# A perceiver kernel: the low parts of the probabilities subtracted in two halves of 512 columns

## The chip, the core and the metric

The kernel runs on one core of one Trainium2 chip. The metric is the device time of one execution in microseconds (us), the median over runs. The engines are TensorE (PE; its weight loads are listed as PEld), VectorE (DVE), ScalarE (ACT), GpSimd (POOL) and SyncE (SP).

## What is computed

Two perceiver layers on x (8 sequences of 64 tokens, 128 features) with a context of 8 x 1601 x 96. Each layer is a cross attention (16 heads of 64), a self attention and a feed-forward part, each added to x after a layer norm. The change is in the cross attentions alone:

```python
def xattn(x, context, Wq, Wk, Wv, Wo, bo, mask):      # once per layer; layer 0 has a mask of keys
    q, k, v = heads(norm(x) @ Wq), heads(context @ Wk), heads(context @ Wv)
    attn = softmax(q @ k.T * 64 ** -0.5 (+ mask))     # 8 x 16 heads x 64 queries x 1601 keys
    return merge(attn @ v) @ Wo + bo
```

## The kernel before

The key and value weights are absorbed: queries are multiplied by the key weights first, so scores are taken against the raw context, and the value weights are applied after the sum over keys. For one sequence ("batch") there are ROWS = 16 x 64 = 1024 rows (head and query), kept as 8 blocks of 128. Keys go in chunks of 128 (the last one has 65). The second cross attention (x1) has 13 chunks, so 8 x 13 = 104 steps; the first (x0), with the inputs at hand, takes the branch with 4 chunks a batch, so 32 steps. Together 136 steps.

Precision near float32 comes from splitting each operand into a float16 high part and a float16 low part. A step g works on a score tile of chunk keys x 1024 rows:

- PE, `pe_scores`: three matmuls of 512 columns for each half of the tile (lines 336 to 338), for the step g + 2.
- ACT, `act_exp` (line 457): P32 = exp(scores), 1024 wide; then `act_high` (line 466): Ph = float16 copy of P32, 1024 wide.
- DVE, `dve_low` (line 508): Pl = P32 - Ph, 1024 wide, float16, the low part of the probabilities.
- PE, `pe_out`: for each of the 8 blocks three matmuls of 97 or 96 columns: Ph with the high context (line 351), Ph with the low context (353), Pl with the high context (355), summed in PSUM over the chunks of a batch.

P32, Ph, Pl and the scores are doubled by the parity of g. Semaphores of each attention count steps: `scores`, `exp`, `p_high`, `p_low`, `out`. A softmax needs the maximum of each row ahead of the scores; it is taken one batch ahead: PE writes products of a query block with a slice of keys into one of two spare PSUM banks (`pe_misc` "max", line 312), DVE reduces them (line 516). After the last of a batch, DVE rounds (lines 536, 542), PE transposes the maxima ("shift", line 320) and DVE writes them into the queries (line 521). Other work in the two spare banks is "rows" (transposes of finished outputs, lines 326 and 478) and in x0 "head" (transposes of later context, lines 584, 599, 600).

The order of all this is fixed by hand: a list of events for each step, which use the two spare banks in turn, so an event waits until the event two before it has been read. In a step PE takes scores half 0, event 0, scores half 1, event 1, output blocks 0 to 3, event 2, output blocks 4 to 7, further events. DVE takes events 0 and 1 of the step, then `dve_low` of the next step, then the other events. At the start of each batch `dve_norm` (lines 547, 552) divides the finished batch, ahead of the step's events; PE's first output matmul of the batch waits for it. After the last step PE takes the projection of all heads (`pe_heads_out`, line 390).

Line 508 has its like in the last part of the kernel, where the experts' hidden values are split the same way: line 1299 casts 512 float32 columns to float16 and line 1301 subtracts them, 512 wide.

Of the kernel before, what the change touches and what calls it, by code (L numbers as in the profile page):

```python
# [23 lines left out]
ALU = mybir.AluOpType  # L24
# [9 lines left out]
ROWS = HEADS * S  # L34
BLOCKS = ROWS // P
HALF = 512
# [74 lines left out]
def chunk(c):  # L111

    return c * P, min(P, KEYS - c * P)
# [9 lines left out]
def perceiver(nc, a, out):  # L123
    ctx = ExitStack()
    with ctx:
        def sb(name, shape, dt=F32):
            return ctx.enter_context(nc.sbuf_tensor(name, shape, dt))
# [3 lines left out]
        def sem(name):  # L131
            if name not in sems:
                sems[name] = ctx.enter_context(nc.semaphore(name))
            return sems[name]
# [10 lines left out]
        P32 = pool32[:, 0:2048]  # L145
        rowsO = pool32[:, 2048:2048 + BLOCKS * CD].rearrange("p (j d) -> p j d", j=BLOCKS)
        Ph = sb("Ph", [P, 2 * ROWS], F16)
        Pl = sb("Pl", [P, 2 * ROWS], F16)
# [153 lines left out]
        def pe_misc(pe, t, e):  # L302

            what, b, k = e
            o = t.bank(e)
            free, count = t.free(e)
            if count > 1:
                pe.wait_ge(free, count - 1)
            if what == "max":
                j, s = divmod(k, t.ns)  # L310
                k0, n = t.slices[s]
                ins = nc.tensor.matmul(o[:, 0:n], Qh[0:t.mrows, b * ROWS + j * P:b * ROWS + (j + 1) * P],  # L312
                                       ctxTh[0:t.mrows, b * KPAD + k0:b * KPAD + k0 + n],
                                       start=True, stop=t.mask != "full")
                if t.mask == "full":
                    ins = nc.tensor.matmul(o[:, 0:n], ch[:, H_IND:H_IND + P], maskb[:, k0:k0 + n],
                                           start=False, stop=True)
            elif what == "shift":
                pe.wait_ge(sem("max_ready"), t.layer * B + b + 1)
                ins = nc.tensor.transpose(o.bitcast(F16)[SHIFT:SHIFT + NSH, 0:P], m16[:, :], ident16)  # L320
            elif what == "head":
                ins = pe_head_T(pe, b, k, o)
            else:
                pe.wait_ge(t.sem("normed"), b + 1)
                for j in range(4):
                    ins = nc.tensor.transpose(o[0:CD, j * P:(j + 1) * P], rowsO[:, 4 * k + j, :], ident)  # L326
            ins.then_inc(t.written(e)[0], 1)

        def pe_scores(pe, t, g, half):

            b, i = divmod(g, t.n)
            k0, n = chunk(t.chunks[i])
            o = PS[0:n, g % 2 * ROWS + half * HALF:g % 2 * ROWS + (half + 1) * HALF]
            q = slice(b * ROWS + half * HALF, b * ROWS + (half + 1) * HALF)
            at = slice(b * KPAD + k0, b * KPAD + k0 + n)
            nc.tensor.matmul(o, ctxTh[0:t.krows, at], Qh[0:t.krows, q], start=True, stop=False)  # L336
            nc.tensor.matmul(o, ctxTh[0:CD, at], Ql[0:CD, q], start=False, stop=False)  # L337
            ins = nc.tensor.matmul(o, ctxTl[0:CD, at], Qh[0:CD, q], start=False, stop=t.mask != "full")  # L338
            if t.mask == "full":
                ins = nc.tensor.matmul(o, maskb[:, k0:k0 + n], ch[:, H_IND:H_IND + HALF], start=False, stop=True)  # L340
            return ins

        def pe_out(pe, t, g, blocks):

            b, i = divmod(g, t.n)
            _, n = chunk(t.chunks[i])
            at = b * (NCH * CPAD) + t.chunks[i] * CPAD
            for j in blocks:
                o = PO[:, j, 0:CD + 1]
                q = slice(g % 2 * ROWS + j * P, g % 2 * ROWS + (j + 1) * P)  # L350
                nc.tensor.matmul(o, Ph[0:n, q], ctxNh[0:n, at:at + CD + 1], start=(i == 0 and j % 4 == 0), stop=False,  # L351
                                 skip_group_check=True)
                nc.tensor.matmul(o[:, 0:CD], Ph[0:n, q], ctxNl[0:n, at:at + CD], start=False, stop=False,  # L353
                                 skip_group_check=True)
                ins = nc.tensor.matmul(o, Pl[0:n, q], ctxNh[0:n, at:at + CD + 1], start=False, stop=(i == t.n - 1),  # L355
                                       skip_group_check=True)
            return ins

        def pe_step(pe, t, g):

            b, i = divmod(g, t.n)
            events = t.events[g]
            ahead = g + 2
            if ahead < B * t.n:
                if i == t.n - 2:
                    pe.wait_ge(*t.free(("shift", b + 1, 0)))
                pe.wait_ge(t.sem("exp"), g + 1)
                pe_scores(pe, t, ahead, 0)
            for e in events[0:1]:
                pe_misc(pe, t, e)  # L370
            if ahead < B * t.n:
                pe_scores(pe, t, ahead, 1).then_inc(t.sem("scores"), 1)
            for e in events[1:2]:
                pe_misc(pe, t, e)
            pe.wait_ge(t.sem("p_high"), g + 1)
            pe.wait_ge(t.sem("p_low"), g + 1)
            if i == 0 and b:
                pe.wait_ge(t.sem("normed"), b)
            pe_out(pe, t, g, range(0, 4))
            for e in events[2:3]:  # L380
                pe_misc(pe, t, e)
            pe_out(pe, t, g, range(4, BLOCKS)).then_inc(t.sem("out"), 1)
            for e in events[3:]:
                pe_misc(pe, t, e)
# [34 lines left out]
        def pe_attention(pe, t):  # L419
            if t is att0:  # L420
                pe_absorb(pe, "w0", 1, (bank(2), bank(3)))
                pe.wait_ge(sem("abs"), 8)
                pe_heads(pe, t)
            pe_queries(pe, t)
            pe.wait_ge(sem("ql"), HEADS + (HEADS // 2 if t is att1 else 0))
            if t is att1:
                pe.wait_ge(sem("ql_act"), HEADS // 2)
                pe_busy(bank(0), 6)
            pe_misc(pe, t, ("shift", 0, 0))
            if t is att1:  # L430
                pe_busy(bank(0), 5)
            pe.wait_ge(*t.free(("shift", 0, 0)))
            for g in range(2):
                pe_scores(pe, t, g, 0)
                pe_scores(pe, t, g, 1).then_inc(t.sem("scores"), 1)
            if t is not att1:
                pe.wait_ge(sem("ctx_nl"), B)
            for g in range(B * t.n):
                pe_step(pe, t, g)
            ready = [slice(0, B - 2), slice(B - 2, B)]  # L440
            pe.wait_ge(*t.free(("rows", B - 2, 0)))
            pe.wait_ge(*t.free(("rows", B - 2, 1)))
            pe_heads_out(t, ready[0], range(HEADS))
            for half in range(2):
                pe_misc(pe, t, ("rows", B - 1, half))
            for half in range(2):
                pe.wait_ge(*t.free(("rows", B - 1, half)))
            pe_heads_out(t, ready[1], range(HEADS)).then_inc(sem("heads_p"), 1)

        def act_exp(act, t, g):  # L450

            _, n = chunk(t.chunks[g % t.n])
            at = slice(g % 2 * ROWS, (g % 2 + 1) * ROWS)
            act.wait_ge(t.sem("scores"), g + 1)
            if g >= 2:
                act.wait_ge(t.sem("p_low"), g - 1)
            nc.scalar.activation(P32[0:n, at], PS[0:n, at], ACT.Exp).then_inc(t.sem("exp"), 1)  # L457

        def act_high(act, t, g):
# [41 lines left out]
        def dve_low(dve, t, g):  # L501

            _, n = chunk(t.chunks[g % t.n])
            at = slice(g % 2 * ROWS, (g % 2 + 1) * ROWS)
            dve.wait_ge(t.sem("p_high"), g + 1)
            if g >= 2:
                dve.wait_ge(t.sem("out"), g - 1)
            nc.vector.tensor_tensor(Pl[0:n, at], P32[0:n, at], Ph[0:n, at], ALU.subtract).then_inc(t.sem("p_low"), 1)  # L508

        def dve_misc(dve, t, e):  # L510

# [66 lines left out]
        def pe_head_T(pe, k, g, o):  # L578

            if g == 0:  # L580
                pe.wait_ge(sem("ctx_nl"), k + B + 1)
            for part, src in enumerate((ctxNh, ctxNl)):
                for c in range(GROUP):
                    ins = nc.tensor.transpose(o.bitcast(F16)[0:CD, (part * GROUP + c) * P:(part * GROUP + c + 1) * P],
                                              src[:, bass.ds(k * (NCH * CPAD) + (g * GROUP + c) * CPAD, CD)], ident16)
            return ins
# [1048 lines left out]
```

## Time and profile before

| | |
|---|---|
| median of 3 runs | 724.6 us (724.42 to 725.94) |
| the profiled execution's own time | 722.19 us |
| its span, first to last instruction | 720.4 us, so 1.8 us lie around it |
| mean granted clock of PE | 0.981 of full speed |
| busy: PE, DVE, ACT, POOL | 90%, 74%, 57%, 11% of the span |
| first cross attention, from its first line 508 to its last | 69.7 to 178.5 us of the span |
| second cross attention, the same | 300.3 to 603.1 us |

In a row of the timeline the first number is the start in us from the span's start, the second the duration; "x3" means three instructions of one kind merged into one row. The bracket at the end gives the idle time of the engine ahead of it and what released it. A row of the chain of waits holds only start, duration, engine, tile and line.

### The profile page before, as it was taken

The page shows a single profiled execution, that of the slowest core. Times are in us where ns is not written, and L with a number is a line of the kernel's source. Part 1 is how long each engine was busy: PE and PEld are TensorE (multiplying, and loading weights), DVE is VectorE, ACT ScalarE, POOL GpSimd, SP SyncE. Part 2 cuts the span into 40 slices and gives each one's busy share as a digit, 9 for nine tenths or more (in the row PEclk, how much of TensorE's full clock was granted, in tenths as well). Part 3 has the DMA queues.
Part 4 walks back from the last instruction along what each step waited for, and adds up shares of the span by engine and source line. Part 5 has one row for each costly group of instructions (what it writes and reads, how often), then busy time and mean ns, then how long its engine had stood idle before and what let it go on. Part 6 is the DMA issues. An engine that isn't in the chain of part 4 may idle for free.

```text
span 720.4 us, 13888 instructions
## 1 busy us (share of the span) xinstructions
PE 646.4 (90%) x5785; PEld 400.7 (56%) x5785; DVE 534.5 (74%) x817; ACT 409.7 (57%) x503; POOL 78.4 (11%) x84
## 2 busy tenths in 40 slices
PE   3696899999999789898999999999999999988997
PEld 3442566667665444455666666665656666544332
DVE  3566987884346667799888989889898843277997
ACT  1353678778112406566767677776767883512553
POOL 2705800000000000000000000000000000740121
PEclk9898999999999799999999999999999999999999
DMA  9304300000230000000000000000000003500000
GB/s 226 62 1 119 79 2 1 2 1 3 71 80 1 0 1 0 1 1 2 2 1 2 1 2 1 2 2 1 2 1 2 2 1 83 183 0 1 1 1 15
DMA packets 25688, 17.24 MB, mean 24 GB/s; under 512 B 14084, under 2 KB 23556, under 8 KB 25604
## 3 DMA queue, kind: packets, MB, share of 16 engines
q1 hardware_dynamic: 25621, 16.30, 8.8%
q8 instruction: 48, 0.79, 0.5%
q14 instruction: 19, 0.16, 0.1%
HBM read 16.02 MB, written 0.26 MB: 23 GB/s over the span
## 4 chain that ended last, share of the span: by engine, by line
PE 59%; DVE 27%; issue 5%; ACT 5%; POOL 2%; DMA 1%; SPq 0%; DVEq 0%; ACTq 0%
DVE Pl L508 7%; PE PS L336 6%; PE PS L337 6%; PE PS L338 6%; PE PS L312 6%; PE PS L351 5%; PE PS L355 5%; PE PS L353 4%; PE PS L814 4%; DVE mx L516 3%; PE PS L390 3%; DVE Qh L521 2%; PE PS L326 2%; DVE rows L694 2%; DVE Ql L1301 2%
## 5 line engine op out<-in xcount | busy, mean ns | idle before, releaser
L508 DVE TENSOR_TENSOR Pl<-pool,Ph 128x1024 f16<-128x1024 f32 (+1 forms) x136 | 167.2, 1230 | 32.5 <-ACT Ph L466 31.8
L516 DVE TENSOR_REDUCE mx<-PS 128x1 f32<-128x401 f32 (+1 forms) x272 | 152.7, 581 | 38.4 <-PE PS L312 35.0
L457 ACT ACTIVATE pool<-PS 128x1024 f32<-128x1024 f32 (+1 forms) x136 | 139.0, 1022 | 63.5 <-PE PS L338 62.3
L466 ACT ACTIVATE Ph<-pool 128x1024 f16<-128x1024 f32 (+1 forms) x136 | 143.7, 1056 | 43.7 <-PE PS L355 42.6
L351 PE MATMUL PS<-ctxNh,Ph 128*128 128x97 f16 (+1 forms) x1088 | 157.1, 206 | 9.4 <-DVE pool L552 5.9
L355 PE MATMUL PS<-ctxNh,Pl 128*128 128x97 f16 (+1 forms) x1088 | 156.8, 207 | 0.0
L353 PE MATMUL PS<-ctxNl,Ph 128*128 128x96 f16 (+1 forms) x1088 | 156.4, 205 | 0.0
L351 PEld LDWEIGHTS PS<-ctxNh,Ph 128*128 128x128 f16 (+1 forms) x1088 | 105.8, 97 | 29.8 <-ACT Ph L466 10.5
L353 PEld LDWEIGHTS PS<-ctxNl,Ph 128*128 128x128 f16 (+1 forms) x1088 | 105.6, 97 | 12.8
L336 PE MATMUL PS<-Qh,ctxTh 104*128 104x512 f16 (+3 forms) x272 | 104.3, 383 | 1.5 <-DVE Qh L521 1.3
L355 PEld LDWEIGHTS PS<-ctxNh,Pl 128*128 128x128 f16 (+1 forms) x1088 | 105.6, 97 | 0.0
L337 PE MATMUL PS<-Ql,ctxTh 96*128 96x512 f16 (+1 forms) x272 | 104.0, 382 | 0.0
L338 PE MATMUL PS<-Qh,ctxTl 96*128 96x512 f16 (+1 forms) x272 | 103.2, 380 | 0.0
L312 PE MATMUL PS<-ctxTh,Qh 96*128 96x401 f16 (+1 forms) x272 | 91.9, 338 | 10.7 <-DVE mx L516 5.9
L743 PE MATMUL PS<-ch 128*128 128x512 f16 x220 | 53.2, 395 | 0.7 <-ACT Bh L796 0.7
L312 PEld LDWEIGHTS PS<-ctxTh,Qh 96*128 96x128 f16 (+1 forms) x272 | 26.1, 96 | 45.8 <-DVE mx L516 17.3
L338 PEld LDWEIGHTS PS<-Qh,ctxTl 96*128 96x128 f16 (+1 forms) x272 | 27.3, 100 | 32.8 <-issue 0.8
L814 PE MATMUL PS<-rows,pool 128*96 128x512 f32 x64 | 33.5, 625 | 6.1 <-issue 5.4
L977 POOL MEMSET Ql<- 128x512 f32 x1 | 0.5, 526 | 349.0 <-ACT ctxNh L729 349.0
L1069 ACT ACTIVATE Ql<-PS,vcol 128x512 f32<-128x512 f32 x36 | 24.7, 687 | 22.3 <-PE PS L1536 16.1
L478 ACT ACTIVATE pool<-PS 96x512 f32<-96x512 f32 x32 | 18.7, 591 | 32.2 <-PE PS L326 31.6
L743 PEld LDWEIGHTS PS<-ch 128*128 128x128 f16 x220 | 21.4, 101 | 27.3 <-issue 5.3
(249 smaller groups left out, 845.4 us busy)
## 6 DMA issues: line engine op xcount, KB each, us to landing
pool<-in_ctx_dram SPq DMA_DIRECT2D x8, 432.0 KB, 3.7
ctxTh<-in_L_ffn_w_dram SPq DMA_DIRECT2D x12, 256.0 KB, 5.5
pool<-in_ctx_dram SPq DMA_DIRECT2D x8, 144.0 KB
pool<-in_L_xattn_Wq_dram SPq DMA_DIRECT2D x2, 512.0 KB, 4.6
pool<-in_L_xattn_Wo_dram SPq DMA_DIRECT2D x2, 512.0 KB, 9.4
ctxTl<-in_L_ffn_w_dram SPq DMA_DIRECT2D x4, 256.0 KB, 6.0
pool<-in_L_xattn_Wkv_dram SPq DMA_DIRECT2D x2, 384.0 KB, 8.8
ch<-in_ch_dram SPq DMA_DIRECT2D x1, 552.0 KB, 8.5
```

What stands on the lines that cost most here:

```text
L312: ins = nc.tensor.matmul(o[:, 0:n], Qh[0:t.mrows, b * ROWS + j * P:b * ROWS + (j + 1) * P], ctxTh[0:t.mrows, b * KPAD + k0:b * KPAD + k0 + n],
L336: nc.tensor.matmul(o, ctxTh[0:t.krows, at], Qh[0:t.krows, q], start=True, stop=False)
L337: nc.tensor.matmul(o, ctxTh[0:CD, at], Ql[0:CD, q], start=False, stop=False)
L338: ins = nc.tensor.matmul(o, ctxTl[0:CD, at], Qh[0:CD, q], start=False, stop=t.mask != "full")
L351: nc.tensor.matmul(o, Ph[0:n, q], ctxNh[0:n, at:at + CD + 1], start=(i == 0 and j % 4 == 0), stop=False, skip_group_check=True)
L353: nc.tensor.matmul(o[:, 0:CD], Ph[0:n, q], ctxNl[0:n, at:at + CD], start=False, stop=False, skip_group_check=True)
L355: ins = nc.tensor.matmul(o, Pl[0:n, q], ctxNh[0:n, at:at + CD + 1], start=False, stop=(i == t.n - 1), skip_group_check=True)
L457: nc.scalar.activation(P32[0:n, at], PS[0:n, at], ACT.Exp).then_inc(t.sem("exp"), 1)
L466: nc.scalar.activation(Ph[0:n, at], P32[0:n, at], ACT.Copy).then_inc(t.sem("p_high"), 1)
L508: nc.vector.tensor_tensor(Pl[0:n, at], P32[0:n, at], Ph[0:n, at], ALU.subtract).then_inc(t.sem("p_low"), 1)
L516: nc.vector.tensor_reduce(mx[:, b % 2, k:k + 1], o[:, 0:t.slices[k % t.ns][1]], X, ALU.max)\
L743: nc.tensor.matmul(o, ident16, ch[:, 0:HALF], start=True, stop=True)
```

## The change

The subtraction of step g is issued as two instructions of 512 columns, each of which adds 1 to `p_low`; the semaphore so counts two for each step. PE waits for the first half ahead of output blocks 0 to 3 and for the second half ahead of blocks 4 to 7, behind event 2. ACT's exponential of step g, which overwrites P32, waits for both halves of step g - 2, as before.

```diff
@@ pe_step
             pe.wait_ge(t.sem("p_high"), g + 1)
-            pe.wait_ge(t.sem("p_low"), g + 1)
+            pe.wait_ge(t.sem("p_low"), 2 * g + 1)
             if i == 0 and b:
                 pe.wait_ge(t.sem("normed"), b)
             pe_out(pe, t, g, range(0, 4))
             for e in events[2:3]:
                 pe_misc(pe, t, e)
+            pe.wait_ge(t.sem("p_low"), 2 * (g + 1))
             pe_out(pe, t, g, range(4, BLOCKS)).then_inc(t.sem("out"), 1)
@@ act_exp
-                act.wait_ge(t.sem("p_low"), g - 1)
+                act.wait_ge(t.sem("p_low"), 2 * (g - 1))
@@ dve_low
-            at = slice(g % 2 * ROWS, (g % 2 + 1) * ROWS)
             dve.wait_ge(t.sem("p_high"), g + 1)
             if g >= 2:
                 dve.wait_ge(t.sem("out"), g - 1)
-            nc.vector.tensor_tensor(Pl[0:n, at], P32[0:n, at], Ph[0:n, at], ALU.subtract).then_inc(t.sem("p_low"), 1)
+            for half in range(2):
+                at = slice(g % 2 * ROWS + half * HALF, g % 2 * ROWS + (half + 1) * HALF)
+                nc.vector.tensor_tensor(Pl[0:n, at], P32[0:n, at], Ph[0:n, at], ALU.subtract)\
+                    .then_inc(t.sem("p_low"), 1)
```

## Rows read from the trace of the kernel before

**Rows 1.** The page's busy shares and its chain of waits, by engine and line

```profile
PE 646.4 (90%) x5785; PEld 400.7 (56%) x5785; DVE 534.5 (74%) x817; ACT 409.7 (57%) x503; POOL 78.4 (11%) x84
...
PE 59%; DVE 27%; issue 5%; ACT 5%; POOL 2%; DMA 1%; SPq 0%; DVEq 0%; ACTq 0%
DVE Pl L508 7%; PE PS L336 6%; PE PS L337 6%; PE PS L338 6%; PE PS L312 6%; PE PS L351 5%; PE PS L355 5%; PE PS L353 4%; PE PS L814 4%; DVE mx L516 3%; PE PS L390 3%; DVE Qh L521 2%; PE PS L326 2%; DVE rows L694 2%; DVE Ql L1301 2%
```

**Rows 2.** Line 508, both attentions: min/median/max in ns; PE's waits for it

```profile
L508 DVE TENSOR_TENSOR Pl<-pool,Ph x136: 1209/1216/1841, 69.7 to 601.9; 128x1024 f16<-128x1024 f32 x120, 65x1024 f16<-65x1024 f32 x16
...
PE PS L351 <- DVE Pl L508: 2.8, 5, 1.1
```

**Rows 3.** Timeline of one steady step in the second attention

```profile
401.42 0.21 PE L355 MATMUL PS<-ctxNh,Pl 128*128 128x97 f16 x1
...
401.46 0.34 PE L312 MATMUL PS<-ctxTh,Qh 96*128 96x401 f16 x1
...
401.64 1.22 DVE L508 TENSOR_TENSOR Pl<-pool,Ph 128x1024 f16<-128x1024 f32 x1
...
402.77 1.05 DVE L516 TENSOR_REDUCE mx<-PS 128x1 f32<-128x401 f32 x2
...
403.80 0.21 PE L351 MATMUL PS<-ctxNh,Ph 128*128 128x97 f16 x1
...
404.00 0.57 DVE L516 TENSOR_REDUCE mx<-PS 128x1 f32<-128x401 f32 x1 [0.18 <-PE PS L312]
```

**Rows 4.** Timeline where a batch of the second attention ends

```profile
407.59 1.22 DVE L508 TENSOR_TENSOR Pl<-pool,Ph 128x1024 f16<-128x1024 f32 x1
...
408.84 1.23 DVE L521 TENSOR_TENSOR Qh<-PS,cf 8x1024 f16<-8x1024 f16 x1
...
410.10 0.57 DVE L516 TENSOR_REDUCE mx<-PS 128x1 f32<-128x401 f32 x1
...
410.71 1.23 DVE L508 TENSOR_TENSOR Pl<-pool,Ph 128x1024 f16<-128x1024 f32 x1
...
411.85 1.58 DVE L516 TENSOR_REDUCE mx<-PS 128x1 f32<-128x401 f32 x3
412.48 0.34 PE L312 MATMUL PS<-ctxTh,Qh 96*128 96x401 f16 x1 [0.66 <-DVE mx L516]
...
419.70 1.21 DVE L508 TENSOR_TENSOR Pl<-pool,Ph 128x1024 f16<-128x1024 f32 x1
...
421.17 0.96 DVE L552 TENSOR_TENSOR pool<-PS,rinv 128x768 f32<-128x768 f32 x1
...
422.28 0.20 PE L351 MATMUL PS<-ctxNh,Ph 128*128 128x97 f16 x1 [0.42 <-DVE pool L552]
```

**Rows 5.** Line 508 on the chain of waits: first and last piece of 39

```profile
69.68 1.72 DVE Pl L508
...
601.86 1.23 DVE Pl L508
```

**Rows 6.** Timeline of DVE in the experts' part: the subtraction 512 wide

```profile
661.32 0.69 DVE L1301 TENSOR_TENSOR Ql<-Ql 128x512 f16<-128x512 f32 x1
661.93 0.42 DVE L1299 CAST Ql<-Ql 128x512 f16<-128x512 f32 x1
```

**Rows 7.** Timeline of the last step of the first attention

```profile
177.24 1.22 DVE L508 TENSOR_TENSOR Pl<-pool,Ph 65x1024 f16<-65x1024 f32 x1 [2.60 <-ACT Ph L466]
...
178.61 0.20 PE L351 MATMUL PS<-ctxNh,Ph 65*128 65x97 f16 x1 [0.33 <-DVE Pl L508]
...
179.64 0.55 PE L390 MATMUL PS<-pool,Bh 96*128 96x384 f32 x1
```

**Rows 8.** Timeline of the last step of the second attention

```profile
601.86 1.22 DVE L508 TENSOR_TENSOR Pl<-pool,Ph 65x1024 f16<-65x1024 f32 x1 [1.11 <-ACT Ph L466]
603.23 0.20 PE L351 MATMUL PS<-ctxNh,Ph 65*128 65x97 f16 x1 [1.14 <-DVE Pl L508]
...
604.26 2.16 PE L390 MATMUL PS<-pool,Bh 96*128 96x384 f32 x6
```

**Rows 9.** Timeline of PE: its other three waits for line 508

```profile
71.55 0.20 PE L351 MATMUL PS<-ctxNh,Ph 128*128 128x97 f16 x1 [0.55 <-DVE Pl L508]
...
301.70 0.20 PE L351 MATMUL PS<-ctxNh,Ph 128*128 128x97 f16 x1 [0.60 <-DVE Pl L508]
...
600.89 0.20 PE L351 MATMUL PS<-ctxNh,Ph 128*128 128x97 f16 x1 [0.22 <-DVE Pl L508]
```

## The prediction

> **What bounds the kernel now.** I read the page first. PE is busy 90% of the span and DVE 74%, and the chain of waits lies 59% on PE and 27% on DVE; line 508, the instruction that is split, has 7% of the chain, the largest share of any line [rows 1]. So the line matters, but neither share says whether its length or its first result is what counts. The line's own view and the list of waits answer the first part of that: PE waited for line 508 only 5 times in 136 steps, 2.8 us in all [rows 2]. The purpose one would think of, to let the output matmuls start on half the low parts, has at most these 2.8 us to win.
>
> Then I read the timeline, in three kinds of place. In a steady step of the second attention the subtraction of the next step runs from 401.64 to 402.86, and the output matmuls that read it begin at 403.80 [rows 3]: 0.94 us of slack, PE goes from one matmul to the next, and DVE is the one that waits (0.18 us ahead of its third maximum). There PE is the bound. Where a batch ends it is DVE [rows 4]: subtraction at 407.59, queries (line 521) at 408.84, maximum at 410.10, subtraction at 410.71, maximum at 411.85, all nose to tail, while PE stands 0.66 us ahead of line 312 because the maximum behind the second subtraction frees its bank. Some steps later the subtraction at 419.70 is followed by the division (line 552), for which PE stands 0.42 us. Here nobody waits for Pl itself; the work queued behind it on DVE is what PE needs. The first attention shows the same with two subtractions a batch, and in the first batch of the second attention, which has 3 to 4 maxima a step, a subtraction stands ahead of the maximum that PE waits for in every other step.
>
> The chain in order of time counts these places. It has 39 pieces of line 508 [rows 5]. In 37 the next piece is DVE's own work, in 2 (the last step of each attention) it is PE's line 351. One more subtraction, at 458.76, ends level with the chain in a batch end like the others, so I count 38: 13 in the first attention, 25 in the second (7 in its first batch, 2 at the end of that batch, 3 at each of five more, 1 ahead of the last).
>
> **What the change costs on DVE.** One instruction of 1024 columns becomes two of 512, 136 times. Line 508 lasts 1.22 us, but 1.14 us after its start the next instruction starts (410.71 to 411.85) [rows 4]. The nearest row for a half is line 1301, also a float16 result of a float32 less a float16, 512 wide, all in SBUF: 0.69 us, and 0.61 us from its start to that of the next (661.32 to 661.93) [rows 6]. Two halves so hold DVE for 0.61 + 0.61 = 1.22 us where one held it for 1.14, and the last result comes at 0.61 + 0.69 = 1.30 us where it came at 1.22. Either way +0.08 us a step.
>
> From below, halves with no fixed part would hold DVE 0.57 us each: +0. Line 1301's fixed part speaks against it: 2 x 0.61 is more than 1.14 [rows 4, 6]. From above, the second half starts only after the first has ended, as line 521 does behind the subtraction, 0.03 us after its end (408.81 to 408.84) [rows 4]: 0.69 + 0.03 + 0.69 = 1.41, +0.19 us; without the gap 1.38, +0.16. The second half has no wait of its own and is of the same shape as the first, and a subtraction followed by another instruction over all 128 partitions overlaps [rows 4, 6], so I take +0.08.
>
> The Trainium skill, in VectorE: DVE Perf Modes, § Two Vector instructions with no wait between them, gives a reason for both rows: an instruction is held until the earlier ones have finished if it starts in another group of 32 partitions than the last access of its kind; line 521 writes at partition 96, the halves all start at 0. By that rule it is +0.08 a piece, +2.3 us in all. The same page, § The DRAIN you can't avoid, says that the next operation does not start until the pipe is empty; by that sentence alone it would be the upper end, +6.6 us in all. The trace has both cases, side by side.
>
> Where it is paid: on the 38 pieces, 38 x 0.08 = +3.0 us. In the other 98 steps DVE's own waits take it up (0.18 us ahead of a maximum in the steady step [rows 3], against 0.08), and the second half is ready some 0.8 us ahead of its readers. If that cover were gone it would be 136 x 0.08 = 10.9 us. Queued behind the longer subtraction are the maxima, the division and line 521, and for these PE waits as said. ACT's exponential, two steps on, waits for both halves, so 0.08 us later; it is held by the scores, not by Pl.
>
> **What it costs on PE.** One more wait a step ahead of block 4. The nearest row is an event in the same place: line 312 waits for its bank, long free, and starts 0.04 us behind line 355 (401.42 to 401.46) [rows 3], the pace of the output matmuls themselves (1.03 us for 24 [rows 8]). A wait that is already fulfilled costs nothing; I take 0. The other end is a wait that stops the pipe, so that a matmul lasts its whole 0.21 us and not 0.04.
>
> **What it gains.** In the last step of the first attention PE stands 0.33 us, until 178.61, 0.15 us behind the end of line 508 [rows 7]. With halves the first is ready at 177.24 + 0.69 + 0.15 = 178.08, before PE is free at 178.28, and the second at 177.24 + 1.30 + 0.15 = 178.69, before blocks 0 to 3 are through (178.28 + 0.52 = 178.80). The whole wait goes: -0.33. In the last step of the second PE stands 1.14 us until 603.23 [rows 8]. The first half is ready at 602.70, blocks 0 to 3 end at 603.22, the second half is ready at 603.31, blocks 4 to 7 end at 603.83 where line 390 began at 604.26: -0.43. Here PE's new wait takes 0.09 us of what the first gave. Both times line 390 follows on PE with nothing else to wait for, so the gain stays.
>
> The three other waits [rows 9] win nothing. At 71.55 and 301.70 the outputs would start earlier, but PE's next stop is a wait for DVE work behind the subtraction; at 600.89 it is the last subtraction, which ACT releases.
>
> **Sum.** +3.0 - 0.33 - 0.43 = +2.3 us. The profiled execution took 722.19, which makes 724.5; the median of the runs is 724.6, 2.4 us above it, and on that scale the forecast is 726.9 us.
>
> **Rivals.**
> - *No overlap between the halves.* 38 x 0.19 = 7.2; the ends still give 0.33 and, with the second half at 603.42, 0.32: +6.6, 731.2 us; with 0.16 a piece +5.4, 730.0 us. For it: line 521's start behind the subtraction. Against: every other pair.
> - *Absorbed: no measurable change.* If at the batch ends the delays don't add up, because a wait behind them is really set by PE or ACT, half the pieces remain: 19 x 0.08 - 0.76 = +0.8, 725.4 us. It decides below (1.45 + 0.76) / 0.08 = 28 pieces. For it: a chain names one path, and 1.45 us is near. Against: DVE has no idle time within the stretch of rows 4.
> - *Faster: PE's earlier start counts everywhere it waited.* Then 0.55, 0.53 and 0.22 from rows 9 come to the 0.76, in all -2.0 us, 722.6, if DVE's lengthening goes into slack. It decides only if a piece costs less than (2.0 - 1.45) / 38 = 0.016 us, a fifth of what rows 4 and 6 give. The Trainium skill has a rule for this side, in Perfetto Trace Analysis, § Optimizing Scalar/DVE Operations: if Vector is not saturated but causes bubbles on others, smaller instructions may finish work sooner. By the shares DVE is not saturated; where PE waits for it, it is.
> - *PE's new wait is not free.* One slot of 0.04 us in each of 136 steps: +5.8 on top, 732.7 us. Against: line 312 in rows 3.
>
> **How the numbers follow.** Forecast 0.58 (its own range 725.8 to 727.8: 0.06 to 0.09 us a piece, and the spread of medians), absorbed 0.20, no overlap 0.10, faster 0.08, PE's wait 0.04. A measurement of this kernel can tell about 0.2% from no change, 1.45 us (its runs went from 724.42 to 725.94). Of the forecast's 0.58 some 0.06 falls within that. Slower 0.52 + 0.10 + 0.04 = 0.66, same 0.20 + 0.06 = 0.26, faster 0.08. The range goes from 723.8, which is halves at no cost with the two ends gained, to 730.0, no overlap without a gap. Outside are faster, PE's wait and half of no overlap: 0.17.
>
> **What would show it.** Line 508 x272, near 0.69 us each; second half 0.61 us behind the first; DVE's busy time up by 136 x (2 x 0.69 - 1.22) = 22 us, of which the overlap hides half. Batch ends: from the subtraction that stood at 407.59 to line 312 behind it 0.16 us more, PE's wait 0.66 grown to about 0.74, the one ahead of line 351 0.42 to 0.50. Steady steps keep their length. PE waits for line 508 at the ends only 0.0 and about 0.6 + 0.09 us. Wrong it would be if the halves lie 0.7 us or more apart, if steady steps grow by more than 0.02 us (PE's wait or DVE's slack), or if the batch ends take no longer.

## The result, and the profile after

The changed kernel takes 729.05 us (median of 16 runs, 726.58 to 732.54), the one before 724.95 us (16 runs): ratio 1.0055, 95% interval 1.0034 to 1.0076, so +4.0 us with 2.5 to 5.5. The forecast was slower by 2.3 us, just below that interval. The direction holds, and so does the account of the steady steps and the batch ends; one term of the sum was much too small, and the profile shows which.

The page of the changed kernel: busy shares, chain of waits, then line 510 (508 before) by itself and who waited for it, beside [rows 1, 2].

```profile
PE 650.6 (89%) x5785; PEld 403.0 (55%) x5785; DVE 548.1 (75%) x953; ACT 410.2 (56%) x503; POOL 76.2 (10%) x84
...
PE 55%; DVE 29%; issue 5%; ACT 5%; SPq 2%; POOL 2%; DMA 1%; DVEq 0%; ACTq 0%
DVE Pl L510 9%; PE PS L336 6%; PE PS L337 6%; PE PS L338 6%; PE PS L312 5%; PE PS L351 4%; PE PS L355 4%; PE PS L353 4%; DVE mx L519 4%; PE PS L817 4%; PE PS L391 3%; DVE Qh L524 2%; DVE pool L555 2%; DVE rows L697 2%; DVE Ql L1304 2%
...
L510 DVE TENSOR_TENSOR Pl<-pool,Ph x272: 676/683/2254, 71.3 to 612.0; 128x512 f16<-128x512 f32 x120, 65x512 f16<-65x512 f32 x16
...
  ACT pool L458: 3.0, 2
  PE PS L351: 1.1, 2
```

DVE has 136 instructions more and its share of the chain rose from 27% to 29%. The median half lasts 0.683 us, as line 1301 said. But one half lasted 2.25 us; where it stands is shown below.

The batch end that stands in [rows 4], in the timeline of the changed kernel:

```profile
416.31 1.29 DVE L510 TENSOR_TENSOR Pl<-pool,Ph 128x512 f16<-128x512 f32 x2
417.63 1.23 DVE L524 TENSOR_TENSOR Qh<-PS,cf 8x1024 f16<-8x1024 f16 x1
...
419.50 0.69 DVE L510 TENSOR_TENSOR Pl<-pool,Ph 128x512 f16<-128x512 f32 x1
...
420.11 0.68 DVE L510 TENSOR_TENSOR Pl<-pool,Ph 128x512 f16<-128x512 f32 x1
...
420.71 1.58 DVE L519 TENSOR_REDUCE mx<-PS 128x1 f32<-128x401 f32 x3
...
421.34 0.34 PE L312 MATMUL PS<-ctxTh,Qh 96*128 96x401 f16 x1 [0.73 <-DVE mx L519]
...
431.21 0.20 PE L351 MATMUL PS<-ctxNh,Ph 128*128 128x97 f16 x1 [0.49 <-DVE pool L555]
```

The second half starts 0.61 us behind the first (419.50 to 420.11), 0.08 us before the first has ended. The pair holds DVE for 1.21 us (to 420.71) where one held it for 1.14, and lasts 1.29 us where one lasted 1.22. PE's waits grew from 0.66 to 0.73 and from 0.42 to 0.49. This is the forecast's picture, at 0.07 us a piece.

Steady steps keep their length. The first line 336 of three steps in a row, in the kernel before and then in the changed one:

```profile
396.62 0.38 PE L336 MATMUL PS<-Qh,ctxTh 104*128 104x512 f16 x1
...
399.30 0.38 PE L336 MATMUL PS<-Qh,ctxTh 104*128 104x512 f16 x1
...
402.15 0.38 PE L336 MATMUL PS<-Qh,ctxTh 104*128 104x512 f16 x1
```

```profile
402.49 0.38 PE L336 MATMUL PS<-Qh,ctxTh 104*128 104x512 f16 x1
...
405.34 0.38 PE L336 MATMUL PS<-Qh,ctxTh 104*128 104x512 f16 x1
...
408.02 0.38 PE L336 MATMUL PS<-Qh,ctxTh 104*128 104x512 f16 x1
```

Both times the steps take 2.68 and 2.85 us.

The last step of each attention, beside [rows 7, 8]:

```profile
182.94 1.29 DVE L510 TENSOR_TENSOR Pl<-pool,Ph 65x512 f16<-65x512 f32 x2 [2.53 <-ACT Ph L467]
...
183.82 0.21 PE L351 MATMUL PS<-ctxNh,Ph 65*128 65x97 f16 x1
...
184.86 2.49 PE L391 MATMUL PS<-pool,Bh 96*128 96x384 f32 x7
...
611.43 1.29 DVE L510 TENSOR_TENSOR Pl<-pool,Ph 65x512 f16<-65x512 f32 x2 [1.05 <-ACT Ph L467]
...
612.26 0.20 PE L351 MATMUL PS<-ctxNh,Ph 65*128 65x97 f16 x1 [0.98 <-DVE Pl L510]
...
613.31 0.88 PE L391 MATMUL PS<-pool,Bh 96*128 96x384 f32 x2
```

From the last subtraction to the heads' projection (line 390 before, 391 now) it was 2.40 us both times; now it is 1.92 and 1.88. PE does not stop ahead of block 4: the outputs of the eight blocks run through in 1.04 and 1.05 us, where they took 1.03.

And the start of the first attention, in the timeline of DVE, POOL and PE:

```profile
71.26 3.04 DVE L510 TENSOR_TENSOR Pl<-pool,Ph 128x512 f16<-128x512 f32 x2 [4.05 <-ACT Ph L467]
...
75.62 0.36 PE L312 MATMUL PS<-ctxTh,Qh 105*128 105x449 f16 x1 [1.80 <-DVE Qh L524]
...
76.25 3.28 DVE L510 TENSOR_TENSOR Pl<-pool,Ph 128x512 f16<-128x512 f32 x2
...
76.88 2.09 POOL L630 TENSOR_TENSOR ctxNl<-pool,ctxNh 128x864 f16<-128x864 f32 x1
...
77.27 2.25 DVE L510 TENSOR_TENSOR Pl<-pool,Ph 128x512 f16<-128x512 f32 x1
...
80.11 0.36 PE L312 MATMUL PS<-ctxTh,Qh 105*128 105x449 f16 x1 [2.12 <-DVE mx L519]
...
81.06 3.13 DVE L510 TENSOR_TENSOR Pl<-pool,Ph 128x512 f16<-128x512 f32 x2
...
89.31 1.28 DVE L510 TENSOR_TENSOR Pl<-pool,Ph 128x512 f16<-128x512 f32 x2
```

While POOL still splits the context into high and low parts, the first three pairs of halves take 3.0 to 3.3 us each, not 1.29, and the fourth 1.98. Before, the longest in the first two steps was 1.72 us ([rows 5], first piece), and the four together lasted 6.4 us where the four pairs last 11.4. From the first subtraction to that of step 4 it is 18.05 us (71.26 to 89.31), where it was 14.34 (69.68 to 84.02).

The stages of each profiled execution, from start to start of rows of the timeline (x0 and x1 are the first and the second cross attention; 521 is the line that writes the maxima into the queries, 524 after the change; the columns from "clear" to "late" are runs e1 to e5 of the next section; us):

| stage | before | after | clear | pool | ends | wait | late |
|---|---|---|---|---|---|---|---|
| up to the first subtraction | 69.68 | 71.26 | 73.20 | 71.50 | 70.81 | 70.56 | 70.03 |
| 1: to the subtraction of step 4 | 14.34 | 18.05 | 14.45 | 16.73 | 15.79 | 14.25 | 18.16 |
| 2: to x0's last line 521 | 74.88 | 75.22 | 75.17 | 74.69 | 74.63 | 74.61 | 75.23 |
| 3: to the heads' projection | 20.74 | 20.33 | 20.34 | 20.87 | 20.33 | 20.87 | 20.89 |
| 4: to x1's first line 521 | 115.74 | 118.31 | 119.91 | 117.19 | 115.84 | 116.99 | 115.79 |
| 5: to x1's last line 521 | 269.76 | 271.60 | 271.67 | 269.76 | 269.78 | 269.78 | 271.65 |
| 6: to the heads' projection | 39.12 | 38.54 | 38.54 | 39.24 | 38.65 | 39.23 | 39.32 |
| 7: to the end | 116.14 | 116.09 | 116.22 | 116.22 | 116.97 | 116.21 | 116.13 |

The spans of before and after differ by 9.0 us, but 1.6 of these lie ahead of the first subtraction and 2.6 in stage 4, where neither kernel has an instruction of the change. These two stages vary by 3.5 and 4.2 us over the seven kernels, whether subtractions are split or not; they are probably why the 16 runs of each kernel spread over 6 to 10 us, and a single span says little. The stages of the attentions repeat far better, but for stage 1. One difference comes with PE's second wait and not with the halves: with whole subtractions, stages 2, 3 and 6 are 74.88, 20.74 and 39.12 us in the kernel before, 74.61, 20.87 and 39.23 with that wait added ("wait").

### The profile page after: what moved, and what is told of

Its sections match the earlier page's. It is cut to its first block, busy times and chain, and to the rows that moved or that the text cites. A ratio compares the mean times of both kernels' runs of the same rounds, so it can differ in the third digit from the quotient of the medians.

```text
span 729.4 us, 14024 instructions
## 1 busy us (share of the span) xinstructions
PE 650.6 (89%) x5785; PEld 403.0 (55%) x5785; DVE 548.1 (75%) x953; ACT 410.2 (56%) x503; POOL 76.2 (10%) x84
## 4 chain that ended last, share of the span: by engine, by line
PE 55%; DVE 29%; issue 5%; ACT 5%; SPq 2%; POOL 2%; DMA 1%; DVEq 0%; ACTq 0%
DVE Pl L510 9%; PE PS L336 6%; PE PS L337 6%; PE PS L338 6%; PE PS L312 5%; PE PS L351 4%; PE PS L355 4%; PE PS L353 4%; DVE mx L519 4%; PE PS L817 4%; PE PS L391 3%; DVE Qh L524 2%; DVE pool L555 2%; DVE rows L697 2%; DVE Ql L1304 2%
## 5 line engine op out<-in xcount | busy, mean ns | idle before, releaser
L510 DVE TENSOR_TENSOR Pl<-pool,Ph 128x512 f16<-128x512 f32 (+1 forms) x272 | 181.0, 707 | 31.1 <-ACT Ph L467 30.7
L458 ACT ACTIVATE pool<-PS 128x1024 f32<-128x1024 f32 (+1 forms) x136 | 139.0, 1022 | 68.3 <-PE PS L338 65.2
```

## The experiments

All start from the changed kernel, but for e7_load_whole, which starts from the kernel before. Ratios are to the kernel before on the same chip.

**Halves only where POOL is idle (e1_clear).**

```diff
-            for half in range(2):
+            pieces = 2 if t is att1 or g >= 5 else 1
+            for k in range(pieces):
...
-                    .then_inc(t.sem("p_low"), 1)
+                    .then_inc(t.sem("p_low"), 2 // pieces)
```

> The change, but in the first 5 steps of the first attention (while POOL still splits the context) the subtraction stays whole; it then adds 2 to the semaphore. Theory A, a subtraction in halves meets POOL twice: the stretch from the first subtraction to that of step 4 goes back from 18.05 us to about 14.3, the rest stays, so +1.4 us against before (35 pieces of 0.07, less 1.0 at the two ends). Theory B, nothing special with POOL, the whole +4.0 us are spread over the pieces on the chain: about +3.7 us.

Ratio 0.9997 (0.9964 to 1.0030): -0.2 us, with -2.6 to +2.2. Theory A's +1.4 lies in it, B's +3.7 doesn't. Stage 1 is back at 14.45 us, stage 5 stays at 271.67. The windows of stage 1 and stage 5 of this kernel (length, busy time of PE, PEld, DVE, ACT and POOL, granted clock of PE, share of DMA, GB/s):

```profile
73.20:87.65 14.45, 13.20 (x150) 8.37 (x148) 13.45 (x15) 11.78 (x16) 13.96 (x8) 1.00 0.48 124
...
303.07:574.74 271.67, 259.11 (x2912) 168.82 (x2912) 243.44 (x433) 191.33 (x190) 0.00 (x0) 1.00 0.01 2
```

**Halves only where POOL works (e2_pool).** The same lines with the condition `t is not att1 and g < 5`.

> Halves only in the first 5 steps of the first attention, whole subtractions elsewhere. Theory A: +3 to +4 us against before, all of it in the stretch from the first subtraction to that of step 4 (14.3 to about 18 us). Theory B: +0.2 us, three pieces of 0.07.

Ratio 1.0032 (1.0005 to 1.0059): +2.3 us, 0.4 to 4.3. B's +0.2 is just outside. A's 3 to 4 lies in the interval; in this trace stage 1 came to 16.73 us, 1.3 short of A's 18, and stages 2, 3, 5 and 6 are those of whole subtractions. The same two windows:

```profile
71.50:88.23 16.73, 13.91 (x148) 9.01 (x146) 16.30 (x18) 11.10 (x15) 14.91 (x10) 0.90 0.41 107
...
300.98:570.74 269.76, 258.80 (x2912) 168.74 (x2911) 237.63 (x345) 191.34 (x190) 0.00 (x0) 1.00 0.01 2
```

Stage 1 depends on how POOL's and DVE's work happen to meet. Over all the profiles it is 14.25 to 15.79 us with whole subtractions (seven profiles, mean 14.7) and 16.73 to 18.16 with halves (four, mean 17.7): +3.0 us, and the two groups don't touch.

**Do POOL and a subtraction exclude each other (e7_load_whole, e8_load_halves)?** The kernel before and the changed one, each with the same extra work on POOL in the second attention, where it has none:

```diff
+        spare = sb("spare", [P, 864])
...
+            nc.gpsimd.memset(spare[:, :], 0.0).then_inc(sem("load"), 1)
...
             pool_attention(pool, att1)
+            pool.wait_ge(sem("x1_exp"), 2)
+            pool.wait_ge(sem("load"), 1)
+            for k in range(100):
+                nc.gpsimd.tensor_tensor(spare[:, :], spare[:, :], spare[:, :], ALU.subtract)\
+                    .then_inc(sem("load"), 1)
+                pool.wait_ge(sem("load"), k + 2)
```

> The kernel before, with 100 extra subtractions on POOL (128 x 864 float32, on a tile of their own, nobody waits for them) during the second attention. A subtraction of DVE there takes 1.22 us alone; with POOL about 1.2 to 2.2 us, as in the first five steps of the first attention.

> The change with the same 100 extra subtractions on POOL. Theory A, POOL and a subtraction of DVE exclude each other for a whole instruction, and POOL gets in between the halves: the two halves together take 0.8 us or more longer than the whole one beside POOL, and the second attention is at least 20 us longer than with whole subtractions and POOL. Theory B, they share a rate: the halves together take 0.1 us more than the whole one, and the second attention about 2 us more.

One run of each: 755.11 us with whole subtractions, 805.30 us with halves. Theory A asked for at least 20 us between them, B for 2; it is 50.2. In the trace of the second, one pair beside POOL:

```profile
342.12 1.50 DVE L511 TENSOR_TENSOR Pl<-pool,Ph 128x512 f16<-128x512 f32 x1
...
343.54 2.11 DVE L511 TENSOR_TENSOR Pl<-pool,Ph 128x512 f16<-128x512 f32 x1
...
341.44 1.63 POOL L984 TENSOR_TENSOR spare<-spare 128x864 f32<-128x864 f32 x1
...
343.15 1.95 POOL L984 TENSOR_TENSOR spare<-spare 128x864 f32<-128x864 f32 x1
```

They take turns. POOL's instruction ends at 343.07, the first half at 343.62; POOL's next, begun at 343.15, ends at 345.10, and the second half at 345.65: each half ends 0.55 us after POOL has. Two halves wait for POOL twice. A whole subtraction can wait only once: in the other trace the ones at this place last 2.0 to 2.3 us where the pair lasts 3.53, as here:

```profile
340.43 2.20 DVE L509 TENSOR_TENSOR Pl<-pool,Ph 128x1024 f16<-128x1024 f32 x1
```

Over the whole time in which POOL had the extra work, a whole subtraction lasted 1.21 to 2.63 us, 1.76 in the mean of 65, and a pair 2.71 to 4.18, 3.17 in the mean of 39: 1.4 us more, where theory A asked for 0.8. The whole ones went past the 2.2 us expected of them. The stage from x1's first line 521 to its last:

```profile
298.67:597.60 298.93, 266.68 (x2911) 169.44 (x2911) 271.28 (x346) 191.35 (x190) 220.80 (x100) 0.99 0.01 2
```

```profile
302.38:648.03 345.65, 291.58 (x2912) 184.57 (x2912) 319.19 (x434) 191.22 (x190) 189.96 (x100) 0.90 0.01 1
```

The first fence is the kernel with whole subtractions, the second with halves: 298.93 and 345.65 us, where they are 269.76 and 271.60 without the extra work. The price of a split rose from 1.8 to 46.7 us by work on an engine that nothing else in that stage waits for. The granted clock of PE is lower in the second (0.90 against 0.99), but that does not explain the price: DVE's busy time grew by 47.9 us (271.28 to 319.19) and its idle time did not (27.65 and 26.46 us), so the lengthening lies in DVE's own instructions.

The Trainium skill has this rule, in SBUF — State Buffer, § SBUF: two separate sides: VectorE and GpSimd share a pair of SBUF ports under an exclusive lock, held for a whole instruction, and an operation of VectorE with two SBUF inputs contends for it with one of GpSimd that reads SBUF. The turns in these rows, each half ending 0.55 us behind POOL, agree.

**Halves only in the last steps (e3_ends, and again as e9_ends_again).** The condition `g == B * t.n - 1`.

> Halves only in the last step of each attention. If the gain at the ends is real: from the last subtraction to the first matmul of the heads' projection 1.9 us where it was 2.40, twice, so -1.0 us in all. If the gain is given back behind them: 0.

> The same kernel as the one with halves only in the last step of each attention, timed again, since its first interval reached from -0.44% to +0.11%. By the stages of its trace it is 1.1 us faster than the kernel before: ratio 0.9985. If that is given back elsewhere: 1.000.

In both traces stages 3 and 6 are 20.33 and 38.65 us, where whole subtractions have 20.87 and 39.23 (the column "wait"): -0.54 and -0.58, -1.1 us in all, as expected. The times don't confirm it: 0.9984 (0.9956 to 1.0011), and then 1.0027 (1.0004 to 1.0050) on another chip. The two pull in opposite directions around an effect of 0.15%; whether this version beats the kernel before stays open. One part of the answer is in the last stage, 7, of these two traces. The windows of that stage in the trace of e3_ends and in that of e4_wait:

```profile
605.83:722.81 116.98, 102.95 (x482) 49.29 (x479) 80.65 (x148) 44.25 (x64) 30.91 (x19) 0.98 0.15 43
```

```profile
606.29:722.45 116.16, 101.50 (x482) 48.78 (x479) 80.64 (x148) 44.24 (x64) 30.92 (x19) 1.00 0.15 44
```

It is 117.0 us long in e3_ends and in e9_ends_again, where the other columns of the table have 116.1 to 116.2, so 0.8 of the 1.1 us is given back there; the granted clock is 0.98 and not 1.00. A stage 7 of 116.9 us also came up in e8_load_halves, so it need not be due to this version, and two traces can't tell. By ratio to the kernel before, both measurements lie below the changed kernel's 1.0055, but the second interval overlaps with its (1.0034 to 1.0076).

**PE's second wait alone (e4_wait).** No subtraction is split; each adds 2.

> No subtraction is split (each adds 2), but PE keeps its second wait ahead of block 4 in all 136 steps. Theory: a fulfilled wait is free, 0.0 us. Rival: one slot of 0.04 us a step, +5.8 us, steady steps of the second attention longer than 2.85 and 2.68 us.

Ratio 1.0011 (0.9985 to 1.0036), so at most +2.6 us, not 5.8. Stage 5, full of steady steps, is 269.78 us against 269.76, and stages 2, 3, 5 and 6 together are 404.49 us against 404.50. The added wait shifts time between stages 2, 3 and 6, by up to 0.27 us, but costs nothing in sum.

**Both halves awaited ahead of block 0 (e5_late).**

```diff
-            pe.wait_ge(t.sem("p_low"), 2 * g + 1)
+            pe.wait_ge(t.sem("p_low"), 2 * (g + 1))
```

> All subtractions in halves, but PE waits for both ahead of block 0. Theory: the only gain of the change is the early start in the two last steps. From the last subtraction to the heads' projection 2.47 us (2.40 + 0.07), twice, where the change has 1.9; everything else as with the change: about +1.1 us against it, +5 us against before. Rival, the early start also helps elsewhere: more than 1.5 us over the change, and longer batches.

Ratio 1.0077 (1.0039 to 1.0115): +5.6 us, 2.8 to 8.3. From the last subtraction to the heads' projection it is 2.47 us both times (181.84 to 184.31, 608.60 to 611.07), as expected to the hundredth:

```profile
181.84 1.29 DVE L510 TENSOR_TENSOR Pl<-pool,Ph 65x512 f16<-65x512 f32 x2 [2.53 <-ACT Ph L467]
...
184.31 0.55 PE L391 MATMUL PS<-pool,Bh 96*128 96x384 f32 x1
```

Stages 1, 2 and 5 are those of the change, to 0.11 us. The early start helps at the two ends, 0.55 and 0.59 us, and in one more place: stage 6 is 0.78 us longer than with the change (39.32 and 38.54), so the early start also won 0.19 us ahead of the last subtraction.

**Quarters in the second attention (e6_quarters).**

```diff
-            for half in range(2):
+            pieces = 4 if t is att1 else 1
+            for k in range(pieces):
...
+                if pieces == 1 or k % 2:
+                    ins.then_inc(t.sem("p_low"), 2 if pieces == 1 else 1)
```

> Second attention in quarters of 256 (each second one counts), first attention whole. Theory A, each further instruction holds DVE 0.07 us longer: the seven batches of the second attention go from 269.8 to about 269.8 + 3 x 1.87 = 275.4 us, a little more where the slack of 0.18 us of the steady step runs out. Theory B, the lengthening comes from the second semaphore step or the order, not from the number of instructions: as with halves, 271.6 us.

Ratio 1.0089 (1.0056 to 1.0121). Stage 5 is 276.32 us, a little over A's 275.4 and far from B's 271.6; four quarters last 1.42 us, 0.20 more than one whole, about three times the 0.07 of halves:

```profile
402.51 1.42 DVE L512 TENSOR_TENSOR Pl<-pool,Ph 128x256 f16<-128x256 f32 x4
...
298.59:574.91 276.32, 259.41 (x2912) 168.20 (x2912) 253.43 (x609) 191.34 (x190) 0.00 (x0) 1.00 0.01 2
```

## Why the prediction was right, and which term was too small

The terms of the sum, in us. Stage 1 is measured as the difference of the means over all profiles, the others from the stage table, against the kernel before and against the column "wait" (whole subtractions, PE's second wait there):

| term | forecast | against before | against "wait" |
|---|---|---|---|
| stage 1: two pieces on the chain, beside POOL | +0.16 | +3.0 | +3.0 |
| stage 2: 11 pieces | +0.88 | +0.34 | +0.61 |
| stage 3: end of the first attention | -0.33 | -0.41 | -0.54 |
| stage 5: 24 pieces | +1.92 | +1.84 | +1.82 |
| stage 6: one piece and the end of the second attention | -0.35 | -0.58 | -0.69 |
| sum | +2.3 | +4.2 | +4.2 |

The forecast has the right sign, and the reason that it gave for the second attention holds. But the largest cost, stage 1, it priced at almost nothing; without that stage the sum would be +1.2 us where the forecast has +2.1. That the time fell into the stated range is in part luck: 729.05 us lies nearer to the 730.0 and 731.2 us of the rival "no overlap" than to the 726.9 of the forecast, and beyond the forecast's own 725.8 to 727.8. Only the trace tells the two apart.

The last matmuls ahead of the outputs in the first attention's last step, before and after, to be read with "the gain at the ends" below:

```profile
177.95 0.33 PE L584 MATMUL PS<-ch,ctxNl 128*96 128x128 f16 x3
...
183.65 0.33 PE L587 MATMUL PS<-ch,ctxNl 128*96 128x128 f16 x3
```

- *Where it is paid*: right in the second attention. DVE's batch ends lengthen, steady steps don't, and PE waits 0.07 us longer at the two stops of [rows 4]. Quarters raise the price of stage 5 from 1.8 to 6.6 us. In stage 2 the pieces came to no more than 0.61 us of 0.88; why less there was not tried.
- *The halves overlap*: right, 0.61 us from start to start and 0.07 us a piece, not the 0.16 to 0.19 of the rival "no overlap", which is out.
- *The second wait on PE is free*: right in sum, shown by itself.
- *The gain at the ends*: right in place, too small in size. From the last subtraction to the heads' projection it is 0.48 us in the first attention (forecast 0.33) and 0.52 in the second (forecast 0.43). In the first, the forecast took PE to be free at 178.28, the modelled end of the matmuls ahead. But a matmul that waits for nothing starts sooner: ahead of the last outputs stand three short matmuls, and the outputs follow their start after 0.66 us before (to 178.61) and after 0.17 us now (to 183.82), so the wait was worth 0.49 us and not 0.33. In the second, PE found no wait ahead of block 4 (the forecast had 0.09 us of it). That PE's wait for the first half shrank only from 1.14 to 0.98 us, and not to about 0.7, cost nothing: PE came to it earlier.
- *"On the 38 pieces, 38 x 0.08"*: this is the step that failed. Two of the 38, the first two, lay in a stretch where line 508's own row had a maximum of 1.84 us against a median of 1.22 [rows 2], and the chain's first piece was 1.72 us long [rows 5]. The forecast took the price of a split from undisturbed rows and applied it to pieces that were visibly disturbed. They were priced at 0.16 us together, and splitting the subtractions of that stretch cost 3.0. The turns with POOL are the reason, shown by splitting these alone, by leaving them out, and by bringing POOL to where it had been absent.
- *"It is held by the scores, not by Pl"* (ACT's exponential): wrong in the same stretch, where ACT stood twice, 3.0 us in all, for a pair of halves (the row "ACT pool L458" above).
- The rivals: "absorbed" and "faster" are out by the interval (1.0034 and up). The early start shows no gain at the three other waits; the 0.19 us of stage 6 lie near its start (the third subtraction behind line 524 begins after 4.89 us with the change and 5.08 with both halves awaited), in a place that the forecast did not have. (In the rival "faster", rows 9 give 0.60 us at 301.70 where its sum has 0.53.)

## What to carry to other kernels

A consumer that seldom waits for an instruction has little to gain from having it in pieces, and where its engine sets the pace, all that is queued behind it there pays for each piece (here 0.07 us). The steps to split are those where the consumer stands; whether even that pays here stayed open. Before pricing such a split, compare the longest instance of the line with its median: a line whose instances are long in one stretch may be waiting its turn with another engine there, and in pieces it waits once for each, as it did here. The price should then be taken from that stretch, not from a quiet one.

## What the runs showed that was not expected

The granted clock of PE fell in stage 1 once the subtractions were split: 0.90 or 0.91 in the four profiles with halves there, against 1.00 in the seven with whole ones.

```profile
69.68:84.02 14.34, 12.78 (x149) 8.28 (x147) 13.33 (x15) 11.61 (x16) 13.78 (x8) 1.00 0.50 125
```

```profile
71.26:89.31 18.05, 13.96 (x144) 8.92 (x143) 17.45 (x18) 11.12 (x14) 16.52 (x11) 0.91 0.38 99
```

The first is the kernel before, the second the changed one. PE had stood 1.80 and 2.12 us shortly before, at 75.62 and 80.11. On the chain of waits of the changed kernel its matmuls of 512 columns then lasted twice as long, until 84.56, at the lower of its two levels (1.2 GHz and not 2.4):

```profile
82.52 0.43 PE PS L336
...
84.56 0.22 PE PS L337
```

Little of the 3.0 us is the clock, though. In this trace DVE was busy for 17.45 of the 18.05 us of stage 1, where it was busy for 13.33 of 14.34, and behind the slow matmuls it stood for PE only once, 0.38 us:

```profile
85.22 0.62 DVE L519 TENSOR_REDUCE mx<-PS 128x1 f32<-128x449 f32 x1 [0.38 <-PE PS L312]
```

So at most about 0.4 of this trace's 3.7 us can be the clock's. That the waits brought the clock down is likely, but no run tried it by itself.
